# Maxima of two tiles through two banks, low weight parts from PSUM copies, and both input-gate products ahead of the sums: one change to an eight-core attention and LSTM kernel

## The chip, the cores and the metric

The kernel runs on the 8 cores of one Trainium2 chip, one image of the batch on each core. The metric is the device time in microseconds (us) of the slowest core: the median of 3 runs of the kernel before is 619.58 us (619.57 to 620.92). The cores share no data, so the time is that of the slowest core's own chain of work.

## The reference

For each image (64 x 64 positions, so 4096 tokens of 256 channels) the reference computes

```
n = layernorm(x)                                     # eps 1e-6
q, k, v = relu(n Wq + bq), relu(n Wk + bk), relu(n Wv + bv)     # 32 wide
x = x + relu(softmax(q k^T) v Wo + bo)               # 4096 x 4096 scores
t = layernorm(x)                                     # eps 1e-5
# LSTM-like recurrence over the batch's tokens; one chain per image, h = c = 0 at the start
i, o = sigmoid(t U_i + h V_i + b_i), sigmoid(t U_o + h V_o + b_o)
g = tanh(t U_c + h V_c + b_c)
c = h * c + i * g ;  h = o * tanh(c)
out = x + h
```

The forget gate does not enter the result: the new cell takes the old cell times the old hidden state. All products that need fp32 accuracy are made of f16 parts: a matrix is split into a high part and a low part (value minus high part), and high x high, low x high and high x low are added in PSUM.

## The kernel before

**Tiling.** The 4096 tokens of an image are cut into 64 segments of 64 tokens. All 64 segments run side by side as columns of one recurrence of 112 steps: 48 warm-up steps and 64 that count. Tiles of 128 tokens (32 of them) hold two steps each. At the end the kernel compares the states at the segment borders.

**Stages.** (1) The first stage (to about 67 us) normalises and turns x and makes keys, queries and values, in 8 groups of 512 tokens. (2) The middle stage goes over 32 tiles of queries (`u`) and for each over 8 chunks of 512 keys (`c`). One (u, c) is a slot, and every engine has a `slot(u, c)` function that lists what it does in it. (3) The end stage holds the last recurrence steps: 58 to 61 whole, and 62 to 111 (50 steps) in two halves of the 256 channels (`halved_products` L1209, `halved_step` L684), each half with its own semaphores (`first`, `second`).

**A slot.** TensorE makes the scores of the next chunk (L1097), the score maximum product for a chunk 12 slots ahead (`peak`, L1079 to L1082, row L1081), and mixes the probabilities of the chunk two slots back with the values (L1108 and L1117). ScalarE takes the exponential twice (L907 in f32, L901 in f16), GpSimd subtracts the two (L359), and VectorE reads each peak product into a maximum (`read_peak`, L525 to L527). Tile 1's peaks come in the last steps of the first stage (chunks 0 to 3) and in slots (0, 0) to (0, 3), tile 2's in slots (0, 4) to (1, 3), and so on. One PSUM bank, `peak_ps`, takes all of them: a peak product waits until VectorE has read the one before (`wait(pe, peak_read, ...)`, L1080). At c = 4, VectorE makes a tile's maximum (`maximum`, L529 to L539), at c = 6 TensorE turns it (`turn_max`, L1084 to L1089, which also waits for `t_ready` of the tile two back, given by L618), and ScalarE copies it (L895). The next tile's scores need it.

**Set-up of the recurrence.** In the slots of tiles 0 and 1, VectorE and ScalarE also prepare the recurrence's weights (`recurrence_setup`, L498 to L522). `state_peaks` (L444 to L450) finds the largest weights, `spread_tops` and TensorE's `turn_tops` and `turn_tops_back` (L1287, L1292) spread them over the partitions, `spans` and `factors` make powers of two of them with a root by GpSimd in between (L335), `scale_out_bias` (L438) scales a bias row, `scale_bias` and `split_bias` (L468 to L479) scale and split the gates' bias. ScalarE writes the high parts of the weights V and U, three matrices each (`high_V`, L868, in slots (0, 3) to (0, 5); `high_U`, L873, in slots (1, 0) to (1, 2)). VectorE writes the low parts by multiplying the raw weights again and subtracting the high part (`low_V`, L484, and `low_U`, L489, all operands in SBUF; slots (0, 5), (1, 1), (1, 2) and (1, 3) to (1, 5)). The recurrence's first products, in slot (2, 5), wait for the last of them (`weights_ready`, L1177).

**Order.** Each engine runs its own queue in the order written; between engines there are only semaphores. Nothing is scheduled at run time.

**Halved steps of the end stage.** Per step and half k, VectorE's `cell_half` (L663 to L670) multiplies input gate and candidate (`i_g`, L666), then adds the old cell term (`two_c`, L670). ScalarE takes the tanh (L942), and `high_half` (L672) makes the new hidden state's high part (L674) and the state in f32 (L675), `low_half` the low part (L679). TensorE multiplies: first half's high part, second half's high part, then the low parts (L1211), the output gate (L1233), and input products of later steps (L1168).

Of the kernel before, what the change touches and what calls it, by code (L numbers as in the profile page):

```python
# [7 lines left out]
def metaformer_layer(nc, x, Wq, bq, Wk, bk, Wv, bv, Wo, bo,  # L8
# [18 lines left out]
    P = 128  # L27
# [29 lines left out]

    LEAD = 4
# [12 lines left out]
    with ctx:  # L71
# [3 lines left out]
        def sem(name):  # L75
# [71 lines left out]
        peaks_ready, tops_turned, tops_spread, tops_back, var_scaled, wo_ready, conv_ready, weights_ready = (  # L147
            sem("peaks_ready"), sem("tops_turned"), sem("tops_spread"), sem("tops_back"), sem("var_scaled"), sem("wo_ready"), sem("conv_ready"), sem("weights_ready"))
        V_high, U_high, edge_rows = sem("V_high"), sem("U_high"), sem("edge_rows")
# [31 lines left out]

        def wait(eng, s, value):

            if value > 0:
                eng.wait_ge(s, value)
# [192 lines left out]
        def _(dve):  # L378
# [102 lines left out]
            def low_V(g):  # L481
                dve.wait_ge(V_high, g + 1)
                cols = slice(g * C, (g + 1) * C)
                V.scalar_tensor_tensor(V_lo[:, :, cols], V_raw[:, :, g, :], halves[g] * 0.5 * Z, V_hi[:, :, cols], ALU.mult, ALU.subtract)  # L484

            def low_U(g):
                dve.wait_ge(U_high, g + 1)
                cols = slice(g * C, (g + 1) * C)
                last = V.scalar_tensor_tensor(U_lo[:, :, cols], U_raw[:, :, g, :], U_by[:, g:g + 1], U_hi[:, :, cols], ALU.mult, ALU.subtract)  # L489
                if g == 2:  # L490
                    last.then_inc(weights_ready, 1)
# [6 lines left out]
            def recurrence_setup(u, c):  # L498

                if u == 0:  # L500
                    if c < 3:
                        state_peaks(c)
                    if c == 3:
                        spread_tops(misc, 4, 2)
                    if c == 4:
                        spans()
                    if c == 5:
                        scale_out_bias()
                        low_V(0)
                    if c == 6:  # L510
                        factors()
                    if c == 7:
                        scale_bias()
                if u == 1:
                    if c == 0:
                        split_bias()
                    if c in (1, 2):
                        low_V(c)
                    if c in (3, 4, 5):
                        low_U(c - 3)  # L520
                    if c == 6:
                        first_state()  # L522


            def read_peak(u, c):  # L525
                dve.wait_ge(peak_scored, CHUNKS * u + c + 1)
                V.tensor_reduce(chunk_max[:, c:c + 1], (peak_ps if u else first_peak_ps)[:, :], AX.X, ALU.max).then_inc(peak_read, 1)  # L527
# [309 lines left out]
        def _(act):  # L837
# [27 lines left out]
            def high_V(g):  # L865
                if g == 0:
                    act.wait_ge(l_loaded, 16 * 9)
                A.activation(V_hi[:, :, g * C:(g + 1) * C], V_raw[:, :, g, :], ACT.Copy, scale=(0.25, 0.5, 0.25)[g] * Z).then_inc(V_high, 1)  # L868
# [84 lines left out]
            def slot(u, c):  # L953
# [5 lines left out]
                if (u, c) in ((0, 3), (0, 4), (0, 5)):  # L959
                    high_V(c - 3)  # L960
                if (u, c) in ((1, 0), (1, 1), (1, 2)):
                    high_U(c)
# [63 lines left out]
        def _(pe):  # L1026
# [52 lines left out]
            def peak(u, c):  # L1079
                wait(pe, peak_read, CHUNKS * u + c)  # L1080
                E.matmul((peak_ps if u else first_peak_ps)[:, :], queries[:, u * P:(u + 1) * P], keys[:, c * CH:(c + 1) * CH],  # L1081
# [92 lines left out]
            def inputs_ig(t, which=range(IG)):  # L1174

                if t == 0:
                    pe.wait_ge(weights_ready, 1)  # L1177
# [236 lines left out]
```

## Time and profile before

| | us |
|---|---|
| median of 3 runs, slowest core | 619.58 |
| the profiled execution, its own time | 620.34 |
| its span, slowest core (core 2) | 618.5 |
| spans of the 8 cores | 614.9 to 618.5 |
| TensorE busy in the span | 538.2 |
| VectorE busy | 504.1 |
| ScalarE busy | 456.3 |
| GpSimd busy | 367.5 |

The profiled execution's time is its span and 1.84 us around it. It lies 0.76 us above the median of the runs. The page's strip of 40 slices shows all engines loosely used up to about slice 7 (some 110 us) with a granted TensorE clock of half to full, and TensorE at 90% or more of nearly every slice behind it. Busy times of TensorE overlap, since matmuls are pipelined: starts, not durations, say how fast they go.

### The profile page before, as it was taken

The numbers are of one execution on the slowest core, as the hardware profiler recorded it, in microseconds if no ns is written. First come the engines' busy times: TensorE is split into PE (matmuls) and PEld (weight loads), VectorE is DVE, ScalarE is ACT, GpSimd is POOL, SyncE is SP. The second block draws the span as 40 slices with busy tenths as digits, with TensorE's granted clock in tenths as the row PEclk, the third lists the DMA queues.
The fourth block names the chain that finished last, engine by engine and source line by source line (L and its number), as shares of the span: only waits on it lengthen the run. The fifth ranks groups of instructions, "written<-read, shape, count | busy, mean of one in ns | idle before, by whom it ended". The sixth has DMA issues, their size and how long they took to land.

```text
span 618.5 us, 25879 instructions; the slowest of 8 cores (614.9 to 618.5 us)
## 1 busy us (share of the span) xinstructions
PE 538.2 (87%) x10325; PEld 465.1 (75%) x10325; DVE 504.1 (81%) x1834; ACT 456.3 (74%) x1187; POOL 367.5 (59%) x404
## 2 busy tenths in 40 slices
PE   0688565899999999999999999999987999999994
PEld 0465243688878878887887888888787899999993
DVE  3797489778888888888888888899866798888885
ACT  2599365889998998999899899989985444445442
POOL 7265454888888888888888888888884000000000
PEclk9999666899999999999999999999989999999997
DMA  7900000000000000000000000000000121111111
GB/s 153 240 7 2 2 1 0 3 3 3 4 3 2 3 4 2 4 2 3 4 3 2 4 3 3 4 2 3 3 3 3 36 55 30 33 33 30 29 28 29
DMA packets 12812, 12.03 MB, mean 19 GB/s; under 512 B 2705, under 2 KB 12690, under 8 KB 12690
## 3 DMA queue, kind: packets, MB, share of 16 engines
q1 hardware_dynamic: 12258, 10.33, 7.3%
q8 instruction: 83, 1.36, 0.9%
q14 instruction: 39, 0.32, 0.2%
q10 hardware_dynamic: 432, 0.02, 0.0%
HBM read 6.15 MB, written 4.19 MB: 17 GB/s over the span
## 4 chain that ended last, share of the span: by engine, by line
PE 72%; DVE 14%; ACT 6%; issue 4%; POOL 1%; DMA 1%; ACTq 1%; DVEq 0%; POOLq 0%
PE bank L1168 20%; PE bank L1081 11%; DVE chunk_max L527 9%; PE bank L1097 7%; PE bank L1188 7%; PE bank L1211 6%; PE bank L1233 6%; PE bank L1108 4%; PE bank L1117 3%; PE bank L1032 2%; PE bank L1133 2%; ACT g_n L879 1%; PE bank L1140 1%; PE bank L1248 1%; DMA bqk_raw<-in_L_conv_bk_dram 1%
## 5 line engine op out<-in xcount | busy, mean ns | idle before, releaser
L359 POOL TENSOR_TENSOR probs_lo<-probs,probs_hi 128x512 f16<-128x512 f32 x256 | 292.4, 1162 | 64.1 <-ACT probs_hi L901 63.1
L527 DVE TENSOR_REDUCE chunk_max<-bank 128x1 f32<-128x512 f32 x256 | 175.7, 686 | 34.7 <-PE bank L1081 31.3
L907 ACT ACTIVATE probs<-bank 128x512 f32<-128x512 f32 x256 | 152.8, 597 | 9.8 <-PE bank L1097 8.1
L901 ACT ACTIVATE probs_hi<-bank 128x512 f16<-128x512 f32 x256 | 153.4, 599 | 0.0
L1081 PE MATMUL bank<-keys,queries 128*128 128x512 f16 x256 | 102.5, 401 | 34.1 <-DVE chunk_max L527 29.9
L1168 PE MATMUL bank<-l_lo,U_hi 128*128 128x128 f16 x672 | 131.9, 220 | 0.0
L1168 PE MATMUL bank<-l_hi,U_hi 128*128 128x128 f16 x672 | 131.9, 220 | 0.0
L1168 PE MATMUL bank<-l_hi,U_lo 128*128 128x128 f16 x672 | 131.6, 220 | 0.0
L1097 PE MATMUL bank<-queries,keys 128*128 128x128 f16 x1024 | 102.3, 224 | 0.8 <-ACT probs_hi L901 0.7
L1108 PE MATMUL bank<-vals,probs_hi 128*128 128x66 f16 x1024 | 75.9, 197 | 0.0
L1168 PE MATMUL bank<-ones,bias_parts 128*128 128x128 f16 x336 | 74.0, 220 | 0.0
L1108 PEld LDWEIGHTS bank<-vals,probs_hi 128*128 128x128 f16 x1024 | 62.3, 100 | 15.3 <-issue 3.2
L1168 PEld LDWEIGHTS bank<-l_hi,U_hi 128*128 128x128 f16 x672 | 66.0, 98 | 10.0
L1168 PEld LDWEIGHTS bank<-l_lo,U_hi 128*128 128x128 f16 x672 | 66.0, 98 | 0.0
L1168 PEld LDWEIGHTS bank<-l_hi,U_lo 128*128 128x128 f16 x672 | 66.0, 98 | 0.0
L1117 PE MATMUL bank<-vals,probs_lo 128*128 128x33 f16 x1024 | 65.4, 178 | 0.1
L1097 PEld LDWEIGHTS bank<-queries,keys 128*128 128x128 f16 x1024 | 63.3, 99 | 2.7 <-ACT probs_hi L901 1.0
L1081 PEld LDWEIGHTS bank<-keys,queries 128*128 128x128 f16 x256 | 25.2, 98 | 51.7 <-DVE chunk_max L527 45.1
L937 ACT ACTIVATE t_ig<-bank 128x128 f32<-128x128 f32 x100 | 22.3, 275 | 51.1 <-PE bank L1211 51.1
L1233 PE MATMUL bank<-h_lo,V_hi 128*128 128x64 f16 x448 | 50.9, 193 | 0.0
L1233 PE MATMUL bank<-h_hi,V_hi 128*128 128x64 f16 x448 | 50.8, 193 | 0.0
L1233 PE MATMUL bank<-h_hi,V_lo 128*128 128x64 f16 x448 | 50.8, 192 | 0.0
(200 smaller groups left out, 1434.4 us busy)
## 6 DMA issues: line engine op xcount, KB each, us to landing
x_all<-in_x_dram SPq DMA_DIRECT2D x16, 256.0 KB, 9.0
out_dram<-y_out SPq DMA_DIRECT2D x64, 64.0 KB, 2.1
V_raw<-in_L_ffn_V_i_dram SPq DMA_DIRECT2D x1, 256.0 KB, 9.1
U_raw<-in_L_ffn_U_i_dram SPq DMA_DIRECT2D x1, 256.0 KB, 8.6
V_raw<-in_L_ffn_V_c_dram SPq DMA_DIRECT2D x1, 256.0 KB, 7.8
U_raw<-in_L_ffn_U_c_dram SPq DMA_DIRECT2D x1, 256.0 KB, 7.8
V_raw<-in_L_ffn_V_o_dram SPq DMA_DIRECT2D x1, 256.0 KB, 7.1
U_raw<-in_L_ffn_U_o_dram SPq DMA_DIRECT2D x1, 256.0 KB, 7.0
```

What stands on the lines that cost most here:

```text
L359: pool.tensor_tensor(probs_lo[:, k % PARTS, :], probs[:, k % FULL, :], probs_hi[:, k % PARTS, :], ALU.subtract).then_inc(low_done, 1)
L527: V.tensor_reduce(chunk_max[:, c:c + 1], (peak_ps if u else first_peak_ps)[:, :], AX.X, ALU.max).then_inc(peak_read, 1)
L901: A.activation(probs_hi[:, k % PARTS, :], score_ps[k % 2][:, :], ACT.Exp, bias=LN_SHIFT, scale=score_scale).then_inc(high_done, 1)
L907: A.activation(probs[:, k % FULL, :], score_ps[k % 2][:, :], ACT.Exp, bias=LN_SHIFT, scale=score_scale).then_inc(exp_done, 1)
L1081: E.matmul((peak_ps if u else first_peak_ps)[:, :], queries[:, u * P:(u + 1) * P], keys[:, c * CH:(c + 1) * CH], start=True, stop=True).th ...
L1097: last = E.matmul(score_ps[c % 2][:, j * P:(j + 1) * P], keys[:, c * CH + j * P:c * CH + (j + 1) * P], queries[:, u * P:(u + 1) * P], star ...
L1108: last = E.matmul(mix_ps[:, 0:2 * VW], probs_hi[:, k % PARTS, part], vals[:, t, :], start=t == 0, stop=False, skip_group_check=True)
L1117: last = E.matmul(mix_ps[:, 0:VW], probs_lo[:, k % PARTS, part], vals[:, t, 0:VW], start=False, stop=t == TILES - 1, skip_group_check=True)
L1168: E.matmul(area, a, b, start=k in (0, IG) or halved and k == PRODUCTS, stop=False, skip_group_check=True)
L1188: return E.matmul(gate_area(m, j)[:, n % PER, :], w[:, c, j * P:(j + 1) * P], h[:, c, :], start=False, stop=False, skip_group_check=True)
L1211: return E.matmul(half_area(m, j)[:, n % PER, :], w[:, c, j * P:(j + 1) * P], h[:, c, :], start=False, stop=False, skip_group_check=True)
L1233: return E.matmul(gate_area(m, j)[:, n % PER, :], w[:, c, j * P:(j + 1) * P], h[:, c, :], start=False, stop=False, skip_group_check=True)
```

## The change

- **Peaks.** The peaks of tiles 1 and 2 now use two banks in turn: odd chunks go to `z_ig[1]`, a bank of the recurrence that is idle then. From chunk 2 of tile 1 on, a peak waits for the read of the one two before, not of the one before. From tile 3 on all is as it was.
- **Low parts.** ScalarE makes each scaled weight matrix twice: the f16 high part as before, and the same product in f32 into a PSUM bank (`z_o` or `z_ig[0]` in turn). VectorE's low part is now one subtraction of the high part from that bank. ScalarE waits, before it writes a bank again, until the low part two before has been made. One semaphore, `low_parts_done`, replaces `weights_ready`; the first recurrence products wait for all 6.
- **Places.** `high_V` moves to slots (0, 1), (0, 4), (0, 6), `high_U` to (1, 1), (1, 2), (1, 3). On VectorE, everything in `recurrence_setup` is given a new slot, as the diff shows; the last low part comes in slot (2, 1).
- **End stage.** In a halved step VectorE makes the input-gate products of both halves and then both sums, where it made product and sum of the first half and then of the second.

```diff
+    HIGH_V_AT, HIGH_U_AT = ((0, 1), (0, 4), (0, 6)), ((1, 1), (1, 2), (1, 3))
...
+        def scaled_part(k):
+            return (z_o, z_ig[0])[k % 2][:, 0:2 * C].rearrange("p (c n) -> p c n", c=KC)
...
+        def peak_bank(u, c):
+            if u == 0:
+                return first_peak_ps
+            return z_ig[1] if u < LAG and c % 2 else peak_ps
...
             def low_V(g):
-                V.scalar_tensor_tensor(V_lo[:, :, cols], V_raw[:, :, g, :], halves[g] * 0.5 * Z, V_hi[:, :, cols], ALU.mult, ALU.subtract)
+                V.tensor_tensor(V_lo[:, :, cols], scaled_part(g), V_hi[:, :, cols], ALU.subtract).then_inc(low_parts_done, 1)
...
             def recurrence_setup(u, c):
-                if u == 0:
-                    if c < 3:
-                        state_peaks(c)
-                    if c == 3:
-                        spread_tops(misc, 4, 2)
-                    if c == 4:
-                        spans()
-                    if c == 5:
-                        scale_out_bias()
-                        low_V(0)
-                    if c == 6:
-                        factors()
-                    if c == 7:
-                        scale_bias()
-                if u == 1:
-                    if c == 0:
-                        split_bias()
-                    if c in (1, 2):
-                        low_V(c)
-                    if c in (3, 4, 5):
-                        low_U(c - 3)
-                    if c == 6:
-                        first_state()
+                if (u, c) == (0, 0):
+                    state_peaks(0)
+                    state_peaks(1)
+                if (u, c) == (0, 1):
+                    state_peaks(2)
+                if (u, c) == (0, 3):
+                    spread_tops(misc, 4, 2)
+                    spans()
+                    scale_out_bias()
+                if (u, c) == (0, 4):
+                    low_V(0)
+                if (u, c) == (0, 6):
+                    factors()
+                    low_V(1)
+                if (u, c) == (0, 7):
+                    low_V(2)
+                if (u, c) == (1, 1):
+                    scale_bias()
+                    low_U(0)
+                if (u, c) == (1, 3):
+                    split_bias()
+                if (u, c) == (1, 6):
+                    low_U(1)
+                if (u, c) == (1, 7):
+                    first_state()
+                if (u, c) == (2, 1):
+                    low_U(2)
...
             def cell_half(k, sig, count):
                 V.scalar_tensor_tensor(i_g[:, part], t_ig[:, part], 1.0, t_ig[:, S + k * SEGS:S + (k + 1) * SEGS],
                                        ALU.add, ALU.mult).then_inc(sig.i_g_ready, 1)
+
+            def sum_half(k, sig, count):
+                part = slice(k * SEGS, (k + 1) * SEGS)
                 dve.wait_ge(sig.i_g_ready, count)
                 dve.wait_ge(sig.hc_ready, count)
                 V.tensor_tensor(two_c[:, k, :], i_g[:, part], hc[:, k, :], ALU.add).then_inc(sig.c_ready, 1)
...
                 for k, sig, count in pair:
                     cell_half(k, sig, count)
+                for k, sig, count in pair:
+                    sum_half(k, sig, count)
...
             def high_U(g):
                 if g == 0:
                     act.wait_ge(var_scaled, 1)
-                A.activation(U_hi[:, :, g * C:(g + 1) * C], U_raw[:, :, g, :], ACT.Copy, scale=U_by[:, g:g + 1]).then_inc(U_high, 1)
+                wait(act, low_parts_done, 3 + g - 1)
+                A.activation(U_hi[:, :, g * C:(g + 1) * C], U_raw[:, :, g, :], ACT.Copy, scale=U_by[:, g:g + 1])
+                A.activation(scaled_part(3 + g), U_raw[:, :, g, :], ACT.Copy, scale=U_by[:, g:g + 1]).then_inc(U_high, 1)
...
             def peak(u, c):
-                wait(pe, peak_read, CHUNKS * u + c)
+                wait(pe, peak_read, CHUNKS * u + c - (1 if 0 < u < LAG and CHUNKS * u + c > CHUNKS + 1 else 0))
```

`low_U` and `high_V` change in the same way as `low_V` and `high_U`.

## Rows read from the trace of the kernel before

**Rows 1.** Busy time by engine in stretches: start:end, length, PE, PEld, DVE, ACT, POOL, PEclk.

```profile
70.00:76.00 6.00, 3.74 (x15) 1.42 (x15) 2.77 (x4) 2.25 (x5) 1.15 (x1) 0.50 0.00 0
76.00:86.10 10.10, 6.57 (x56) 4.22 (x54) 7.39 (x19) 6.35 (x13) 3.59 (x4) 0.50 0.00 0
86.10:107.40 21.30, 11.04 (x120) 7.60 (x118) 20.76 (x37) 11.65 (x25) 13.59 (x12) 0.66 0.00 1
...
505.30:604.40 99.10, 99.10 (x2329) 96.87 (x2325) 87.12 (x503) 48.05 (x201) 0.00 (x0) 1.00 0.13 31
```

**Rows 2.** The chain that ended last, 86.1 to 107.4 us, its shares by line.

```profile
by line: DVE chunk_max L527 27.6%; DVE V_lo L484 11.1%; DVE bias_parts L479 9.1%; issue 8.6%; DVE U_lo L489 7.8%; PE bank L1081 5.8%; DVE Wo_x L438 5.1%; DVE max_cols L538 4.7%; DVE bias_raw L472 4.3%; DVE bias_parts L478 4.1%; DVE bank L61
```

**Rows 3.** Timeline of VectorE: start, duration, operation, [idle before, releaser].

```profile
76.05 0.69 DVE L527 TENSOR_REDUCE chunk_max<-bank 128x1 f32<-128x512 f32 x1 [0.70 <-PE bank L1081]
...
82.29 0.69 DVE L527 TENSOR_REDUCE chunk_max<-bank 128x1 f32<-128x512 f32 x1 [1.32 <-PE bank L1081]
...
104.14 1.64 DVE L489 SCALAR_TENSOR_TENSOR U_lo<-U_raw,U_by,U_hi 128x512 f16<-128x512 f32 x1
...
106.64 0.73 DVE L489 SCALAR_TENSOR_TENSOR U_lo<-U_raw,U_by,U_hi 128x512 f16<-128x512 f32 x1
108.20 0.69 DVE L527 TENSOR_REDUCE chunk_max<-bank 128x1 f32<-128x512 f32 x1 [0.83 <-PE bank L1081]
```

**Rows 4.** Timeline of GpSimd, three subtractions in one row.

```profile
101.86 3.38 POOL L359 TENSOR_TENSOR probs_lo<-probs,probs_hi 128x512 f16<-128x512 f32 x3 [3.38 <-ACT probs_hi L901]
```

**Rows 5.** VectorE by line, 70 to 110 us: count, then busy us, mean ns, idle before.

```profile
L527 DVE TENSOR_REDUCE chunk_max<-bank 128x1 f32<-128x512 f32 x20 | 13.7, 686 | 7.4 <-PE bank L1081 7.1
L489 DVE SCALAR_TENSOR_TENSOR U_lo<-U_raw,U_by,U_hi 128x512 f16<-128x512 f32 x3 | 3.1, 1040 | 0.0
L484 DVE SCALAR_TENSOR_TENSOR V_lo<-V_raw,V_hi 128x512 f16<-128x512 f32 x3 | 3.0, 1010 | 0.1
...
L438 DVE TENSOR_SCALAR Wo_x<-Wo_x,qkv_by 1x256 f32<-1x256 f32 x1 | 1.1, 1077 | 0.0
```

**Rows 6.** VectorE by line, 20 to 66 us: the subtraction with one PSUM operand.

```profile
L563 DVE TENSOR_TENSOR g_lo<-bank,g_hi 128x512 f16<-128x512 f32 x14 | 8.9, 678 | 2.3 <-ACT g_hi L850 2.3
```

**Rows 7.** ScalarE by line, 70 to 110 us.

```profile
L907 ACT ACTIVATE probs<-bank 128x512 f32<-128x512 f32 x17 | 10.1, 597 | 8.7 <-PE bank L1097 7.8 <-POOL probs_lo L359 0.7
...
L873 ACT ACTIVATE U_hi<-U_raw,U_by 128x512 f16<-128x512 f32 x3 | 2.2, 724 | 1.4 <-DVE var_by L464 1.4
L868 ACT ACTIVATE V_hi<-V_raw 128x512 f16<-128x512 f32 x3 | 1.9, 625 | 0.0
```

**Rows 8.** Timeline of TensorE: the turn of tile 2's maximum.

```profile
106.86 0.45 PE L1089 MATMUL bank<-ident,max_cols 128*128 128x128 f32 x1 [2.56 <-DVE x_all L618]
```

**Rows 9.** Timeline of VectorE in one halved step of the end stage.

```profile
549.73 0.22 DVE L670 TENSOR_TENSOR two_c<-i_g,hc 128x64 f32<-128x64 f32 x1
549.87 0.22 DVE L666 SCALAR_TENSOR_TENSOR i_g<-t_ig 128x64 f32<-128x64 f32 x1
550.13 0.22 DVE L670 TENSOR_TENSOR two_c<-i_g,hc 128x64 f32<-128x64 f32 x1
550.28 0.22 DVE L674 SCALAR_TENSOR_TENSOR h_hi<-t_o,t_c 128x64 f16<-128x64 f32 x1
...
550.67 0.23 DVE L674 SCALAR_TENSOR_TENSOR h_hi<-t_o,t_c 128x64 f16<-128x64 f32 x1
```

**Rows 10.** ScalarE in the same step: both halves' gate tanh.

```profile
549.16 0.45 ACT L937 ACTIVATE t_ig<-bank 128x128 f32<-128x128 f32 x2 [0.99 <-PE bank L1211]
```

**Rows 11.** Timeline of TensorE in the same step.

```profile
550.70 0.19 PE L1211 MATMUL bank<-h_hi,V_lo 128*128 128x64 f16 x1
...
550.90 0.19 PE L1211 MATMUL bank<-h_hi,V_hi 128*128 128x64 f16 x1
550.96 0.20 PE L1211 MATMUL bank<-h_hi,V_lo 128*128 128x64 f16 x1
...
551.23 0.43 PE L1211 MATMUL bank<-h_lo,V_hi 128*128 128x64 f16 x8
```

More of the change, by code:

```diff
@@ L146, in metaformer_layer @@
         span_ready, roots_ready = sem("span_ready"), sem("roots_ready")
-        peaks_ready, tops_turned, tops_spread, tops_back, var_scaled, wo_ready, conv_ready, weights_ready = (
-            sem("peaks_ready"), sem("tops_turned"), sem("tops_spread"), sem("tops_back"), sem("var_scaled"), sem("wo_ready"), sem("conv_ready"), sem("weights_ready"))
-        V_high, U_high, edge_rows = sem("V_high"), sem("U_high"), sem("edge_rows")
+        peaks_ready, tops_turned, tops_spread, tops_back, var_scaled, wo_ready, conv_ready = (
+            sem("peaks_ready"), sem("tops_turned"), sem("tops_spread"), sem("tops_back"), sem("var_scaled"), sem("wo_ready"), sem("conv_ready"))
+        V_high, U_high, low_parts_done, edge_rows = sem("V_high"), sem("U_high"), sem("low_parts_done"), sem("edge_rows")
         x_loaded = [sem(f"x_loaded{g}") for g in range(GROUPS)]
@@ L488, in low_U @@
                 cols = slice(g * C, (g + 1) * C)
-                last = V.scalar_tensor_tensor(U_lo[:, :, cols], U_raw[:, :, g, :], U_by[:, g:g + 1], U_hi[:, :, cols], ALU.mult, ALU.subtract)
-                if g == 2:
-                    last.then_inc(weights_ready, 1)
+                V.tensor_tensor(U_lo[:, :, cols], scaled_part(3 + g), U_hi[:, :, cols], ALU.subtract).then_inc(low_parts_done, 1)
             def first_state():
@@ L498, in recurrence_setup @@
             def recurrence_setup(u, c):
[L500 to L522 removed]
+                if (u, c) == (0, 0):
[25 more added lines that the diff above has]
+                    low_U(2)
             def read_peak(u, c):
                 dve.wait_ge(peak_scored, CHUNKS * u + c + 1)
[L527 removed]
+                V.tensor_reduce(chunk_max[:, c:c + 1], peak_bank(u, c)[:, :], AX.X, ALU.max).then_inc(peak_read, 1)
             def maximum(u):
@@ L867, in high_V @@
                     act.wait_ge(l_loaded, 16 * 9)
-                A.activation(V_hi[:, :, g * C:(g + 1) * C], V_raw[:, :, g, :], ACT.Copy, scale=(0.25, 0.5, 0.25)[g] * Z).then_inc(V_high, 1)
+                wait(act, low_parts_done, g - 1)
+                A.activation(V_hi[:, :, g * C:(g + 1) * C], V_raw[:, :, g, :], ACT.Copy, scale=(0.25, 0.5, 0.25)[g] * Z)
+                A.activation(scaled_part(g), V_raw[:, :, g, :], ACT.Copy, scale=(0.25, 0.5, 0.25)[g] * Z).then_inc(V_high, 1)
             def high_U(g):
@@ L958, in slot @@
                 exp_full(u, c)
[L959 to L962, printed above, removed]
+                if (u, c) in HIGH_V_AT:
+                    high_V(HIGH_V_AT.index((u, c)))
+                if (u, c) in HIGH_U_AT:
+                    high_U(HIGH_U_AT.index((u, c)))
                 exp_high(u, c)
@@ L1079, in peak @@
             def peak(u, c):
-                wait(pe, peak_read, CHUNKS * u + c)
-                E.matmul((peak_ps if u else first_peak_ps)[:, :], queries[:, u * P:(u + 1) * P], keys[:, c * CH:(c + 1) * CH],
+                wait(pe, peak_read, CHUNKS * u + c - (1 if 0 < u < LAG and CHUNKS * u + c > CHUNKS + 1 else 0))
+                E.matmul(peak_bank(u, c)[:, :], queries[:, u * P:(u + 1) * P], keys[:, c * CH:(c + 1) * CH],
                          start=True, stop=True).then_inc(peak_scored, 1)
@@ L1176, in inputs_ig @@
                 if t == 0:
-                    pe.wait_ge(weights_ready, 1)
+                    pe.wait_ge(low_parts_done, 6)
                 pe.wait_ge(l_lo_done, min(t, TILES - 1) + 1)
```

## The prediction

> **What bounds the kernel now.** I read the strip of 40 slices first: the engines are loose between the end of the first stage and about 110 us, and TensorE is dense behind that. So I took the stretches next [rows 1]. From 70 to 76 us VectorE works 2.77 of 6 us, from 76 to 86.1 us 7.39 of 10.1, and from 86.1 to 107.4 us 20.76 of 21.3, at a TensorE clock of half and two thirds. No other engine comes near in that last stretch (TensorE 11.04, ScalarE 11.65, GpSimd 13.59). The chain of the same stretch is made of VectorE's lines: maxima, low parts, bias parts [rows 2]. So VectorE sets the pace of the set-up. Before 86 us it is the single peak bank: a read takes 0.69 us, and 0.70 us of waiting for the next product stands ahead of it, 1.39 us a slot [rows 3]. In the end stage TensorE is busy for 99.10 of 99.10 us [rows 1], but starts show small holes: the second half's first product starts at 550.96, 0.06 behind its forerunner at 550.90, where starts before it are 0.20 / 7 = 0.029 apart [rows 11]. It waits for the high part that VectorE began at 550.67 and that took 0.23 [rows 9].
>
> What lies between (120 to 505 us) is not touched and just moves with the front.
>
> **The start, part by part.** My milestone is the read at 108.20 [rows 3]. It stands behind the turn of tile 2's maximum, which waited 2.56 us for VectorE's x_all [rows 8]; before it VectorE has everything of slots (0, 0) to (1, 5) to do.
>
> 1. *Two banks, first peaks.* The reads of chunks 2 and 3 of tile 1 and of slot (0, 0) each had 0.70 of wait ahead (one row stands for all [rows 3]). The product now runs beside the read. 3 x 0.70 = 2.1; TensorE's score products lie between the last two, so I take 1.9 (bounds 1.4 and 2.1).
> 2. *Waits between 76 and 86.1 us.* VectorE idles 10.1 - 7.39 = 2.7 us there [rows 1], 1.32 of it ahead of 82.29 [rows 3]: TensorE stood at the turn of the weights' tops, waiting for `state_peaks`, with the peak product behind it. `state_peaks` now ends in slot (0, 1), and the work put into slots (0, 3) and (0, 4) fills later gaps. A wait of about 0.6 ahead of the read in (0, 3) and 0.4 for the turn back stay. Saved 1.7 (bounds 0 and 2.7).
> 3. *Low parts.* Six cost VectorE 3 x 1.010 + 3 x 1.040 = 6.15 us [rows 5]. The new form, one PSUM operand and one f16 operand in SBUF, has its like in L563: 0.678 [rows 6]. Four of six now stand ahead of the milestone: 2.71, saved 3.4. Bounds: 1.0 each, as now, saves 2.1; at 0.6 each it saves 3.8. The rows show why the old form varies: 1.64 at 104.14 while GpSimd subtracts until 105.24, 0.73 at 106.64 with GpSimd idle [rows 3, 4].
> 4. *The bias row L438* takes 1.08 for 256 elements beside GpSimd's work [rows 5]; in slot (0, 3) GpSimd has run out of chunks. Saved 0.5 (0 to 0.9). The other set-up operations cost what they did; where they meet GpSimd changes by chance.
> 5. *ScalarE's copies.* Three more of 0.625 and three of 0.724, 4.05 us in all [rows 7]. No row has ScalarE going from SBUF to PSUM at this size; I take the same times, with 0.5 and 0.9 as bounds. It has 21.3 - 11.65 = 9.7 us free in the last stretch [rows 1]. But three copies come in consecutive slots (1, 1) to (1, 3): each slot then has 2 x 0.597 + 2 x 0.724 = 2.64 us of it, 7.9 in three, ahead of `exp_high`, which the next scores and TensorE's queue behind them wait for. VectorE has as much in these slots: three reads 2.06, a low part 0.68, and the bias lines, 4.3 + 4.1 + 9.1% of 21.3 = 3.7 plus part of the issue time [rows 2]. So ScalarE ties with VectorE; I charge 0.8 (0 to 2). ScalarE's new waits for `low_parts_done`: at (0, 6) it may stand some 0.5 us for the low part of (0, 4), with `exp_high` and the copy of the maximum (L895) behind it, and VectorE has `factors` and a low part to do meanwhile. The old stall of ScalarE for `var_by`, 1.4 us [rows 7], goes, but was hidden.
> 6. *The turn of tile 2's maximum.* From 106.86 [rows 8] to the read at 108.20 pass 1.34 us, of which VectorE filled all but 0.83 with a low part. That part is now elsewhere: charge 0.6 (0.5 to 0.8).
>
> Sum to the milestone: 1.9 + 1.7 + 3.4 + 0.5 - 0.8 - 0.6 = 6.1. Walking all slots with these durations puts the read at 101.4 to 102.1, so 6.1 to 6.8. Two low parts come behind it, 2 x 0.678 = 1.36, into slots with waits left in them: charge 0.5 (0 to 1.36). **Start: 5.6 us saved**; it depends on VectorE being as full as now, and if the bounds went together it would be 1 to 9. What is late next is ScalarE in (1, 1) to (1, 3), then the slot time of GpSimd (3.38 / 3 = 1.13 [rows 4]).
>
> On point 3, the Trainium skill (page "SBUF — State Buffer", section "Who interferes with whom") says that a VectorE instruction with two SBUF inputs and a GpSimd instruction that reads SBUF exclude each other for the whole instruction, and that one with at most one SBUF input outside the two-port modes does not contend. By it 0.678 holds beside GpSimd too; if the new form stalled as the old one does, about 0.35 each, the sum would be 1.4 less. The trace agrees for the old form (1.64 against 0.73 [rows 3, 4]).
>
> A rule against the change: "VectorE: DVE Perf Modes", section on the TRN2 errata, in the Trainium skill, gives a PSUM source a fixed cost of 120 cycles and an SBUF source one of 58, which at 0.96 GHz is an estimated 0.065 us more a copy, 0.4 us for six. The rows have it the other way round, 0.678 from PSUM and 0.73 from SBUF [rows 3, 6], and I go by them.
>
> **The end stage, 50 steps.** Before: product 0.14 ahead of the next start, then a sum that waits for its own product. Second product at 549.87, second sum at 550.13, 0.26 later because it depends on it; independent operations start 0.14 apart (549.73 to 549.87) [rows 9]. Now the second product goes ahead of the first sum: both gate tanh end by 549.16 + 0.45 = 549.61 [rows 10], so it starts at 549.64, the first sum at 549.78 (0.05 later than 549.73), the second at 549.92 (0.21 sooner). Tanh of the first half: 0.05 later, so its high part at 550.33 instead of 550.28, done at 550.55, and TensorE asks for it at 550.70: hidden, with 0.15 of slack left. The second tanh is then held by the first one on ScalarE, and its high part by VectorE's two operations of the first half (0.14 each): 550.33 + 0.28 = 550.61 instead of 550.67. So high and low parts of the second half come 0.06 sooner. TensorE's holes: 0.03 at 550.96, and 0.03 at 551.23 (from 550.96, eight starts at 0.029 give 551.19 to 551.20) [rows 11]; the step that follows has about 0.02. That is 0.08 for two steps, 25 times: 2.0; something stays, I take **1.8 us** (0 to 3.5).
>
> **Sum.** 5.6 + 1.8 = 7.4. The profiled execution has a span of 618.5 and 1.84 around it, 620.34 in all: 620.34 - 7.4 = 612.9. It lay 0.76 above the median; the median becomes 619.58 - 7.4 = **612.2 us**.
>
> **Rivals.**
> - *Only VectorE's shortened work counts.* In the full stretch it is 97% busy [rows 1], so a second bank may bring nothing, its waits coming back elsewhere (ScalarE's copies held up scores). Then 6.15 - 4.07 = 2.1 from the low parts and 1.8 from the end: 615.7. For it: ScalarE's tie. Against: the 3.2 + 2.7 us of idle before 86 us [rows 1]. 0.14.
> - *More waits go.* All idle of points 1 and 2, no charge in 5: 2.1 + 2.7 + 3.8 + 0.9 - 0.6 = 8.9, and 2 from the end: 608.7. 0.08.
> - *The change doesn't do what it says, and the clock decides.* TensorE's queue is in order: where the score ahead of a peak waits for `exp_high`, a free bank changes nothing; at half clock the slots behind the milestone are longer. Some 7 us would have to be lost that way for the 7.4 to vanish: 619.2. 0.04.
> - *Slower: the first half of the end stage becomes its bound.* If the second gate product waits longer than I think, the first sum waits with it, and TensorE stops at 550.70. The slack is 0.20 now; each further 0.1 us costs 50 x 0.1 = 5 us. It decides from a delay of 0.20 + 5.6 / 50 = 0.31 us a step. At 0.40: 50 x 0.20 - 5.6 = 4.4 slower, 624.0. Against: both gate tanh are one pair 0.45 long [rows 10]. 0.05.
>
> **Numbers.** Forecast 0.69, own range 609 to 615.5; rivals as above. The range for 8 of 10 is 608.5 to 616. Under 0.3% (1.9 us) a measurement of this kernel cannot tell a change from none. Faster by more than that: 0.69 + 0.14 + 0.08 = 0.91; same 0.04; slower 0.05.
>
> **What would show it.** Reads in the first slots about 0.7 to 1 us apart, not 1.39; low parts at 0.68 with no 1.5 among them; VectorE's idle in the set-up mostly gone; the milestone near 102 us; after it every distance as before, to the end stage. There, second sums 0.14 behind first ones, not 0.40, and starts 0.03 apart where 0.06 stood. Wrong would be: low parts over 1 us beside GpSimd, ScalarE full in (1, 1) to (1, 3) with TensorE waiting for L901 over 2 us in all, or a first high product in the end stage that waits for VectorE.

## The result: 8.4 us faster, and the profile after

The changed kernel takes 611.81 us (median of 4 runs, 611.33 to 612.28), against 620.25 us for the kernel before in the same comparison (4 runs). The ratio is 0.9864, with a 95% interval of 0.9845 to 0.9882. Forecast were 612.2 us and 7.4 us of gain. Ratios leave out the executions in which a die had a lower granted clock from start to end and a time some per cent longer.

The first stage differs from core to core and from run to run by one or two us, so the comparison by stage starts behind it. On each core I read four marks from VectorE's timeline: its first maximum over 8 chunks (`neg_max`, L531 before, L544 after), the second and the last addition to `x_all` (L618, L631), and the end of the span. "Set-up" is from the first mark to the second, "front and middle" from the first to the third, "end" from the third to the end of the span. Each number is the median of the 8 cores.

| | set-up | front and middle | end | time, us |
|---|---|---|---|---|
| before | 48.2 | 407.0 | 141.6 | 620.25 |
| changed | 43.4 | 401.5 | 137.8 | 611.81 |
| difference | 4.8 | 5.6 | 3.8 | 8.4 |

The parts add up to 9.4, not 8.4, since the time is that of the slowest core with its first stage. The slowest cores of the two profiled executions differ by 618.5 - 609.5 = 9.0: 6.2 in front and middle and 3.8 in the end are gained, and 1.0 is lost ahead of the first mark, which lies at 68.1 and 68.2 us by the medians of the cores.

The strip of the page looks as it did. What moved can be seen in stretches. The slowest core is now core 6, whose first stage ends 0.98 us later than core 2's did before (read at 69.06 in place of 68.08), so its stretches are cut 1 us later. Busy time by engine in stretches of the changed kernel, columns as in [rows 1]:

```profile
71.00:77.00 6.00, 4.24 (x19) 1.69 (x19) 4.53 (x8) 3.62 (x8) 1.15 (x2) 0.50 0.00 0
77.00:87.10 10.10, 7.32 (x68) 5.43 (x68) 8.75 (x24) 7.10 (x14) 6.31 (x6) 0.50 0.00 0
87.10:102.00 14.90, 8.99 (x95) 6.64 (x96) 12.89 (x30) 12.36 (x26) 11.20 (x9) 0.73 0.00 1
...
88.00:98.00 10.00, 7.33 (x74) 5.35 (x72) 8.47 (x14) 10.00 (x22) 6.79 (x7) 0.68 0.01 2
```

VectorE works 4.53 us of the first 6, not 2.77, and 8.75 of the next 10.1, not 7.39 [rows 1]. The full stretch of 21.3 us has become one of 14.9 in which VectorE (12.89) and ScalarE (12.36) are nearly equal. Within it, from 88 to 98 us, ScalarE is busy all the time (10.00) and VectorE is not (8.47). The chain that ended last, 86.2 to 94.2 us, its shares by line:

```profile
by line: ACT probs L929 23.1%; ACT U_hi L894 16.0%; issue 14.4%; ACT probs_hi L923 14.0%; POOL probs_lo L370 12.6%; ACT bank L888 7.3%; ACT bank L895 7.3%; ACT queries L917 3.4%; ACT mix_q L933 1.6%; POOLq L190 0.7%; ACTq L190 0.4%
```

No VectorE line is in it. In the kernel before, VectorE's lines made up the chain of the same part of the work [rows 2]; now ScalarE's do, for these 8 us.

Timeline of VectorE of the changed kernel at the places of [rows 3]:

```profile
69.06 0.69 DVE L540 TENSOR_REDUCE chunk_max<-bank 128x1 f32<-128x512 f32 x1 [2.63 <-PE bank L1103]
...
72.85 2.08 DVE L540 TENSOR_REDUCE chunk_max<-bank 128x1 f32<-128x512 f32 x3 [0.77 <-PE bank L1103]
75.09 0.69 DVE L540 TENSOR_REDUCE chunk_max<-bank 128x1 f32<-128x512 f32 x1 [0.16 <-PE bank L1103]
...
82.56 0.38 DVE L449 TENSOR_SCALAR Wo_x<-Wo_x,qkv_by 1x256 f32<-1x256 f32 x1
...
83.42 1.02 DVE L551 SCALAR_TENSOR_TENSOR max_cols<-neg_max,max_hi 128x1 f32<-128x1 f32 x1
...
103.19 0.69 DVE L540 TENSOR_REDUCE chunk_max<-bank 128x1 f32<-128x512 f32 x1 [1.48 <-PE bank L1103]
```

Three reads now run without a gap (2.08 us for three), and the read of slot (0, 0) has 0.16 us of wait ahead of it, not 0.70 [rows 3]. The milestone of the forecast, the read of slot (1, 6), comes 103.19 - 69.06 = 34.1 us after the read at 69.06; it was 108.20 - 68.08 = 40.1. That is 6.0 less on the slowest cores. From the first mark to this read the medians of the 8 cores are 38.2 and 33.5, 4.7 less: core 2 of the kernel before is one of three cores whose set-up took 0.8 to 1.2 us longer than that of the others.

The low parts, VectorE by line in 70 to 112 us:

```profile
L495 DVE TENSOR_TENSOR V_lo<-bank,V_hi 128x512 f16<-128x512 f32 x3 | 2.0, 682 | 0.0
L500 DVE TENSOR_TENSOR U_lo<-bank,U_hi 128x512 f16<-128x512 f32 x3 | 2.0, 677 | 0.0
```

0.68 us each, beside GpSimd or not; before they took 1.01 and 1.04 [rows 5].

In the end stage, the chain of the changed kernel in four halved steps (start, length, what):

```profile
532.28 0.70 PE bank L1233 x24
532.98 0.35 PE bank L1255 x12
533.33 1.32 PE bank L1190 x22
534.65 0.72 PE bank L1233 x24
535.37 0.35 PE bank L1255 x12
535.72 0.25 PE bank L1270 x2
535.97 1.12 PE bank L1190 x20
537.09 0.70 PE bank L1233 x24
```

and the same of the kernel before, from its chain between 520 and 530 us:

```profile
523.75 0.75 PE bank L1211 x24
...
524.86 1.33 PE bank L1168 x22
526.18 0.80 PE bank L1211 x24
...
528.69 0.75 PE bank L1211 x24
```

The pieces left out of the second list are equal too, so all are as long as they were but one: the 24 products with the hidden state (L1211 before, L1233 after) take 0.70 and 0.72, not 0.75 and 0.80. Two steps last 537.09 - 532.28 = 4.81 us and lasted 528.69 - 523.75 = 4.94: 0.13 us, 25 times, is 3.3 of the 3.8 us. Over the 43 to 46 halved steps of each core that the chain shows, the group takes 0.773 us on average before and 0.705 now, on all 8 cores: 50 x 0.068 = 3.4 us.

### The profile page after: what moved, and what is told of

Its sections match the earlier page's. It is cut to its first block, busy times and chain, and to the rows that moved or that the text cites. A ratio compares the mean times of both kernels' runs of the same rounds, so it can differ in the third digit from the quotient of the medians.

```text
span 609.5 us, 25886 instructions; the slowest of 8 cores (606.7 to 609.5 us)
## 1 busy us (share of the span) xinstructions
PE 533.8 (88%) x10325; PEld 463.3 (76%) x10325; DVE 492.5 (81%) x1834; ACT 453.8 (74%) x1193; POOL 367.4 (60%) x404
## 4 chain that ended last, share of the span: by engine, by line
PE 72%; DVE 13%; ACT 6%; issue 4%; POOL 2%; DVEq 0%; POOLq 0%; ACTq 0%
PE bank L1190 21%; PE bank L1103 11%; DVE chunk_max L540 8%; PE bank L1119 7%; PE bank L1210 7%; PE bank L1255 6%; PE bank L1233 6%; PE bank L1130 4%; PE bank L1139 3%; PE bank L1155 2%; PE bank L1054 2%; PE bank L1111 1%; PE bank L1162 1%; PE bank L1270 1%; ACT g_n L901 1%
```

## The experiments

Times by stage are taken as above. Four kernels with the changed kernel's front (the changed one, end_delay, early19, early18) have set-ups of 43.2 to 43.4 us but front-and-middle sums of 400.9 to 402.1, and the kernel before and the one with the end's order alone, which share a front, have 48.2 and 48.6, 407.0 and 407.6. So a difference under 0.5 us of set-up, or under about 1 us of front and middle, is not told from none. The cores of one kernel differ more, by 1.2 us (before) and 1.4 us (changed) in the set-up.

### The end's order alone

```diff
 # the kernel before
+                for k, sig, count in pair:
+                    sum_half(k, sig, count)
```

> The kernel before with nothing but the new order of the end stage (both gate products, then both sums). Theory A (all the small holes of TensorE behind hidden-state parts close): the last stretch, from the last x_all addition to the end, goes from 141.6 us (median of the cores) to 137.8, as in the changed kernel, and the time is 3.8 us below before, about 616. Theory B (my forecast, only the part of the holes that VectorE's 0.06 us covers): 1.8 us, about 618. If the end stage's gain needed the changed front in some way, nothing: 620.

617.8 us, ratio 0.9954 (0.994 to 0.9968). Set-up 48.6, front and middle 407.6, end 138.1. The front is as before, the end 3.5 us shorter. By the stage, theory A: the end's gain stands by itself, and is 3.5 of the 3.8 us. The group of 24 products takes 0.705 us on average here too. The whole time can't tell the theories apart: 2.9 us below before by the ratio, with an interval of 2.0 to 3.7.

### One bank again

```diff
 # the changed kernel
-            return z_ig[1] if u < LAG and c % 2 else peak_ps
+            return peak_ps
...
-                wait(pe, peak_read, CHUNKS * u + c - (1 if 0 < u < LAG and CHUNKS * u + c > CHUNKS + 1 else 0))
+                wait(pe, peak_read, CHUNKS * u + c)
```

> The changed kernel with one peak bank again (each peak waits for the read before it); places, PSUM copies and end order stay. Theory A (the banks bring what the first slots' 0.70 us waits and the later single-bank waits are worth): the set-up from tile 0's maximum to the second x_all addition, 43.4 us in the changed kernel and 48.2 before, is 2 to 3 us longer than changed, about 46; total about 614.3. Theory B (VectorE is full anyway and the bank is nearly free of effect): under 0.7 us longer, 612. Theory C (all of the set-up's gain is the banks): 48, total 616.5.

613.19 us, ratio 0.9896 (0.9867 to 0.9924). Set-up 45.4, 2.0 more than changed. VectorE's timeline has the old rhythm again, 1.39 us a read:

```profile
73.42 0.69 DVE L540 TENSOR_REDUCE chunk_max<-bank 128x1 f32<-128x512 f32 x1 [0.70 <-PE bank L1103]
74.81 0.69 DVE L540 TENSOR_REDUCE chunk_max<-bank 128x1 f32<-128x512 f32 x1 [0.70 <-PE bank L1103]
76.20 0.69 DVE L540 TENSOR_REDUCE chunk_max<-bank 128x1 f32<-128x512 f32 x1 [0.70 <-PE bank L1103]
```

Theory A, at its lower end, by the set-up; the interval of the whole time overlaps that of the changed kernel.

### Low parts from SBUF, no copies

```diff
 # the changed kernel
-                V.tensor_tensor(V_lo[:, :, cols], scaled_part(g), V_hi[:, :, cols], ALU.subtract).then_inc(low_parts_done, 1)
+                V.scalar_tensor_tensor(V_lo[:, :, cols], V_raw[:, :, g, :], halves[g] * 0.5 * Z, V_hi[:, :, cols], ALU.mult, ALU.subtract).then_inc(low_parts_done, 1)
...
-                wait(act, low_parts_done, g - 1)
...
-                A.activation(scaled_part(g), V_raw[:, :, g, :], ACT.Copy, scale=(0.25, 0.5, 0.25)[g] * Z).then_inc(V_high, 1)
 # U in the same way
```

> The changed kernel with the low parts made from the raw weights in SBUF as before and without ScalarE's six copies and its waits; places, two banks and end order stay. Theory A (the old form stands behind GpSimd's work about half of the time, 0.35 us each, and ScalarE gets 4 us back which it does not need): set-up 1 to 2 us longer than the changed kernel's 43.4, total about 613.3. Theory B (ScalarE's copies are the bound in slots (1, 1) to (1, 3)): set-up the same or up to 1.5 us shorter, total 610.5 to 612.

614.47 us, ratio 0.991 (0.9891 to 0.993). Set-up 44.9 (1.5 more), front and middle 403.7 (2.2 more), end 138.0. Theory A.

### The new places alone

Both edits above in the changed kernel; the end's order stays.

> The changed kernel with one bank and with the low parts from SBUF without copies: only the new places of the set-up's operations, and the new end order, are left. Theory A (banks and copies carry the set-up's 4.8 us): set-up about 47, total about 615.5. Theory B (the new places carry it): set-up 44 to 45, total about 613.

617.64 us, ratio 0.9957 (0.9944 to 0.997). Set-up 48.5, front and middle 407.4, end 137.9. With the end's 3.5 to 3.8 us taken off, this is the kernel before: moving the set-up's operations brings nothing by itself. Theory A, and further than it went: I had expected 47.

### Copies that nobody reads

Low parts from SBUF, but ScalarE's six copies and its waits stay.

> The changed kernel with the low parts made from SBUF as before, while ScalarE still makes its six PSUM copies and keeps its waits. The copies are read by nobody. The changed kernel's set-up is 43.4 us (median of the cores, from tile 0's maximum to the second x_all addition), without copies and with SBUF low parts it was 44.85. Theory A (GpSimd's and VectorE's mutual exclusion is the whole gain of the PSUM form, and ScalarE's copies are hidden): 44.9 again, and the SBUF low parts show again near 1.0 us each on average with some above 1.4. Theory B (the copies cost ScalarE's queue and so the set-up about 0.8, as I forecast): 45.6 or more.

One run: set-up 45.0, front and middle 403.8, end 138.3. Without the copies they were 44.9, 403.7 and 138.0, so no cost of the copies shows here. VectorE by line in the same kernel:

```profile
L495 DVE SCALAR_TENSOR_TENSOR V_lo<-V_raw,V_hi 128x512 f16<-128x512 f32 x3 | 3.6, 1186 | 0.0
L500 DVE SCALAR_TENSOR_TENSOR U_lo<-U_raw,U_by,U_hi 128x512 f16<-128x512 f32 x3 | 3.1, 1030 | 0.0
```

Only the form and the sources of VectorE's instruction differ from the changed kernel: 1.19 and 1.03 us against 0.68. Theory A. The form alone is not what costs: in the kernel before, the old form takes 0.67 us while GpSimd has nothing to do (its timeline [rows 4] is idle for 3.38 us up to 101.86):

```profile
99.56 0.67 DVE L484 SCALAR_TENSOR_TENSOR V_lo<-V_raw,V_hi 128x512 f16<-128x512 f32 x1
```

That VectorE's queue is longer here may hide what ScalarE's copies cost; the last experiment shows a cost of one of its waits.

### A delay in the end stage

```diff
 # the changed kernel; spare is a tile of 128 x 128 f32
+                V.memset(spare[:, :], 0.0)
                 for k, sig, count in pair:
                     sum_half(k, sig, count)
```

> The changed kernel with one more VectorE instruction (a memset of 128 x 128 f32, about 0.13 us of its queue, whose result nobody reads) between the gate products and the sums of each halved step. Theory A (the hidden state is now ready about 0.07 us before TensorE asks for the first low part, and 0.13 to 0.15 before it asks for the high parts): most of 0.13 - 0.07 = 0.06 us comes back in each of 50 steps, end 137.8 + 3 = about 141. Theory B (TensorE has wide slack now): end stays 137.8 to 138.3. Theory C (no slack at all): 50 x 0.13 = 6.5 us more, 144.

One run: end 141.4, 3.6 more; set-up 43.2. The chain has the old lengths again:

```profile
520.44 0.80 PE bank L1235 x24
...
522.95 0.76 PE bank L1235 x24
```

0.80 and 0.76, as 0.80 and 0.75 before. How late the sums become was read from one step:

```profile
521.89 0.17 DVE L706 MEMSET spare<- 128x128 f32 x1
521.97 0.29 DVE L687 TENSOR_TENSOR two_c<-i_g,hc 128x64 f32<-128x64 f32 x2
```

The first sum starts 0.08 us behind the memset. The tanh that waits for it starts 0.64 to 0.65 us behind the first gate product, 0.56 to 0.57 in the changed kernel, so 0.07 to 0.09 us of delay gets through, where 0.13 was expected. 3.6 / 50 = 0.07 us a step comes back. The end is as long as theory A says, but not by its account, which had 0.07 of slack: nearly all of the delay shows, which is theory C with a smaller delay (50 x 0.08 = 4.0). TensorE is hardly ahead of the hidden state. The whole time, 619.2 us, says nothing of this: one core's first mark came at 74.15 us, some 5 us behind the others'.

### Two banks in the old places

```diff
 # the kernel before, with the end's new order
+            return z_ig[1] if u < LAG and c % 2 else peak_ps
 # and the shorter wait in peak, as in the change
```

> The kernel before with the two peak banks and the new end order; set-up operations in their old places, low parts from SBUF. Theory A (the banks work only with the places: in the old ones VectorE is 97% busy from 86 us on, and the turn of the weights' tops holds the queue): set-up 46.5 to 47.5, against 48.2 to 48.6 before; only the first slots' 1.9 us or less is gained. Theory B (banks add their 2.0 us in any place): 46.3. Theory C (banks bring more where the low parts stand behind GpSimd, as the two undone together cost 5.1 and singly 2.0 and 1.5): 45.5 or less.

One run: set-up 45.6, front and middle 404.6, end 138.2. Against the end's order alone (48.6) the banks bring 3.0 us in the old places, 2.6 against the kernel before (48.2). Theory A (46.5 to 47.5) falls: that VectorE is 97% busy behind 86 us does not keep the banks from helping. C's 45.5 or less is the nearest, though its ground, a link to the low parts' waits for GpSimd, was not shown. With this run, the set-ups are:

| set-up, us | one bank | two banks |
|---|---|---|
| old places, SBUF low parts | 48.6 | 45.6 |
| new places, SBUF low parts | 48.5 | 44.9 |
| new places, PSUM low parts | 45.4 | 43.4 |

Banks bring 3.0, 3.7 and 2.0 (differences of unrounded medians); PSUM low parts bring 3.1 with one bank and 1.5 with two. The new places' 0.1 with one bank is nothing, their 0.7 with two is little above the noise. Undone together, the two main parts cost 5.1 us, and singly 2.0 and 1.5: 1.6 us is in neither. I read this as two cures for the same waiting, but no run shows it, and the clock is a rival. The mean granted clock of TensorE in the first 30 us behind the first mark, lowest and highest core, as a share of full speed (the rows know half, 1.2 GHz, and full, 2.4 GHz):

| mean granted clock | one bank | two banks |
|---|---|---|
| old places, SBUF low parts | 0.50 to 0.56 | 0.61 |
| new places, SBUF low parts | 0.50 to 0.56 | 0.61 to 0.67 |
| new places, PSUM low parts | 0.56 | 0.56 to 0.60 |

Where the banks brought most, the clock had also risen most. Against it: with two banks, SBUF low parts and the unread copies the clock was 0.50 to 0.59, and the set-up was 45.0 all the same. How much of each difference is the clock's stays open.

### The bias split behind the addition

```diff
 # the changed kernel
-                if (u, c) == (1, 3):
+                if (u, c) == (1, 5):
                     split_bias()
```

> The changed kernel with split_bias (two VectorE operations, 2.4 us in slot (1, 3)) moved to slot (1, 5), behind the x_all addition, where VectorE idles 1.48 us until tile 2's maximum is turned and GpSimd has nothing to subtract. Theory A (VectorE ahead of that turn is what bounds the set-up's last third): the second x_all addition's milestone and all behind it comes 1.5 to 2 us sooner, set-up 41.5 to 42. Theory B (ScalarE's copies in (1, 1) to (1, 3) bound it): under 0.5 us, 43.

One run: set-up 42.9, front and middle 400.7. The first x_all addition comes 29.6 us after the first mark, not 31.6, as theory A says, but the second gains only 0.4, theory B's size (under 0.5). GpSimd was not idle when the split ran (VectorE's timeline):

```profile
98.89 0.58 DVE L489 CAST bias_parts<-bias_raw 64x768 f16<-64x768 f32 x1
99.50 1.80 DVE L490 TENSOR_TENSOR bias_parts<-bias_raw,bias_parts 32x768 f16<-32x768 f32 x1
101.31 0.69 DVE L540 TENSOR_REDUCE chunk_max<-bank 128x1 f32<-128x512 f32 x1
```

GpSimd subtracts from 95.67 to 100.48 and again from 100.91. The split now ends at 101.30 and the next read stands behind it. So the wait was mostly moved, not removed, and that ScalarE fills 88 to 98 us of the changed kernel fits theory B's ground too. 0.4 us is within the noise of a set-up; which of the two holds the gain down was not separated.

### One or two input products moved in the end stage

```diff
 # the changed kernel
-            EARLY = 3 * PRODUCTS - 1
+            EARLY = 3 * PRODUCTS - 2
```

> The changed kernel with one of each 28 input products of the end stage moved from the even to the odd step, ahead of the output gate's input products. In the changed kernel's trace TensorE still stands 0.14 - 0.056 = 0.085 us, once in two steps, at the first of those (538.37 to 538.51), for the output gate's tanh. Theory A (that stand is the last hole left, and the even step has 0.07 us of slack): 0.055 per two steps, 25 times, end 137.8 - 1.4 = 136.4, time about 0.2% less. Theory B (the even step's hidden state becomes late by as much): end the same, 137.8.

> The same with two products moved. Theory A: the whole stand of 0.085 goes (2.1 us in all), but the even step is 0.11 shorter than the 0.07 of slack allows, so 0.04 comes back in one of two steps: end 136.5 to 136.8, no better than with one. Theory B: 137.8 or more.

With one moved: ratio to before 0.9846 (0.982 to 0.9872), set-up 43.4, end 137.7. With two, one run: set-up 43.4, end 137.8. Theory B for both. Chain of the kernel with two moved:

```profile
523.49 0.79 PE bank L1233 x24
...
524.63 1.34 PE bank L1190 x24
525.97 0.70 PE bank L1233 x24
...
527.27 1.00 PE bank L1190 x18
528.27 0.79 PE bank L1233 x24
```

24 input products now take 1.34 where 22 took 1.32: the stand for the output gate's tanh is gone. But the hidden-state products behind 18 input products take 0.79, and two steps last 528.27 - 523.49 = 4.78, against 4.81. What is taken from one wait stands in the next.

### The changed kernel with ScalarE's third copy a slot later

Joined_b has `HIGH_V_AT` = (0, 1), (0, 4), (0, 7) and one input product moved; joined has the late bias split too.

> The changed kernel with split_bias in slot (1, 5), ScalarE's third V copy in slot (0, 7) instead of (0, 6) (it stood 1.38 us there for the bank), and one input product moved. The sum from tile 0's maximum to the last x_all addition was 401.5 us in the changed kernel and 400.7 with split_bias alone moved. Theory A (the three add): front and middle 399.5 to 400.3, end 136.4, time about 609. Theory B (ScalarE's stand was hidden by VectorE's work and the late split only moves work into the slots behind): front and middle 400.7, time about 610.

> The same with split_bias left in slot (1, 3): the third V copy in (0, 7) and one input product moved. Theory A (ScalarE's stand of 1.38 us held the next tile's scores and with them the set-up): front and middle 400.5, time 609.5 to 610. Theory B (hidden): 401.5, and only the end's 1.4 is gained, about 610.4.

Joined: ratio to before 0.9836 (0.9813 to 0.9859), set-up 42.3, front and middle 400.6, end 137.8. Joined_b: ratio 0.9832 (0.981 to 0.9854), set-up 42.0, front and middle 399.9, end 137.9. The end gains nothing, as above. The third copy's new place brings 43.4 - 42.0 = 1.4 us of set-up against the kernel with one product moved: theory A for joined_b. In both kernels a few cores are about 1.2 us quicker than the rest (changed: two at 42.1, six at 43.3 to 43.6; joined_b: three at 41.0, five at 41.8 to 42.2); like against like, the gain is about 1.2. Joined's 400.6 is theory B's number, but not by its ground, since the stand was not hidden; theory A's end of 136.4 came in neither. ScalarE's timeline at the copy, first of the changed kernel, then of joined_b:

```profile
85.67 0.63 ACT L887 ACTIVATE V_hi<-V_raw 128x512 f16<-128x512 f32 x1 [1.38 <-DVE V_lo L495]
...
87.33 0.27 ACT L917 ACTIVATE queries<-bank 32x128 f16<-32x128 f32 x1
```

```profile
84.68 0.27 ACT L917 ACTIVATE queries<-bank 32x128 f16<-32x128 f32 x1 [0.23 <-PE bank L1111]
...
85.53 0.62 ACT L887 ACTIVATE V_hi<-V_raw 128x512 f16<-128x512 f32 x1
```

L917 copies the turned maximum for the next tile's scores. It came behind the copy and comes ahead of it now, 2.65 us earlier. With the late split on top of it the set-up is 0.4 us longer, within the noise. By set-up joined_b is the best of all; its ratio's interval overlaps the changed kernel's, so the whole time does not tell them apart.

## Why the prediction was right, and where it missed

**Which engine bounds the set-up.** In the kernel before it was VectorE. In the changed kernel it is VectorE only in part: between 86.2 and 94.2 us the chain goes through ScalarE, as shown above. The 5.6 us forecast for the start are the 5.6 of front and middle, and the milestone moved by 40.1 - 34.1 = 6.0 on the slowest cores, forecast 6.1. Part of this is luck. By the medians of all cores the milestone moved by 4.7 and the set-up by 4.8; the last 0.8 of the 5.6 comes behind the set-up, where the forecast had nothing to gain, and is about as large as the noise. The whole time's 8.4 is near the forecast's 7.4 because an end stage 2.0 us better than forecast met 1.0 lost in the first stage. Point by point:

1. *First peaks, 1.9.* From the read of tile 0's last chunk to the read of slot (0, 0): 76.05 - 68.08 = 7.97 before [rows 3], 75.09 - 69.06 = 6.03 now. 1.9. One bank again gives 76.20 - 68.24 = 7.96.
2. *Waits in the second stretch, 1.7.* VectorE's idle time went from 2.71 to 10.10 - 8.75 = 1.35: 1.4.
3. *Low parts, 0.678 each.* 0.682 and 0.677. Undoing them costs 1.5 us of set-up and 2.2 of front and middle. The forecast's 3.4 to the milestone counted their shorter duration (about 1.4) and two parts put behind the milestone (2.0); the second is a loan.
4. *The bias row, 0.5.* 0.38 in place of 1.08: 0.7. More than that was given back by chance: the last operation of tile 1's maximum takes 1.02 at 83.42, where it took 0.16 before; GpSimd now works beside it.
5. *ScalarE ties with VectorE in slots (1, 1) to (1, 3), 0.8.* 12.36 against 12.89 us in 14.9, and more than a tie from 88 to 98 us (10.00 against 8.47). What that cost was not measured by itself. A wait that did cost was another: at slot (0, 6) ScalarE stood 1.38 us for the low part of (0, 4). I gave it some 0.5, saw the copy of the maximum behind it, and charged nothing, as VectorE had other work meanwhile. Moving the copy one slot brought 1.4 us. **This step failed**: the turned maximum waits in ScalarE's queue behind that copy, and the next tile's scores with it. By the medians of the cores, 4.7 in place of 6.1, the 1.4 that is missing is about this wait. That the slowest cores show 6.0 has to do with which core was the slowest before, and no term of the forecast stands for it.
6. *The turn, 0.6.* The read waits 1.48 there, not 0.83 [rows 3]: 0.65.

With ScalarE's copies in both kernels, the same low parts take 1.19 and 1.03 us on average with two SBUF inputs and 0.68 with one. The Trainium skill ("SBUF — State Buffer", "Who interferes with whom") states that a VectorE instruction with two SBUF inputs contends with a GpSimd instruction that reads SBUF, and one with at most one SBUF input, outside the two-port modes, does not; the trace agrees with both halves. On the cost of a PSUM source, the prediction took 0.73 us as the old form's time; undisturbed it also took 0.67, so the rows show the two forms equal (0.67 and 0.68) rather than the other way round. The 0.065 us a part that the prediction estimated for it does not show.

**The end stage: the term was mis-sized.** 1.8 forecast, 3.8 measured (3.5 with that edit alone). The mechanism was right: the second high part comes sooner and closes holes of 0.03 in TensorE's starts. Timeline of ScalarE, then of VectorE, in a halved step of the changed kernel:

```profile
540.16 0.45 ACT L959 ACTIVATE t_ig<-bank 128x128 f32<-128x128 f32 x2 [1.12 <-PE bank L1233]
```

```profile
540.47 0.39 DVE L679 SCALAR_TENSOR_TENSOR i_g<-t_ig 128x64 f32<-128x64 f32 x2 [0.36 <-ACT t_ig L959]
540.78 0.35 DVE L686 TENSOR_TENSOR two_c<-i_g,hc 128x64 f32<-128x64 f32 x2
541.32 0.22 DVE L690 SCALAR_TENSOR_TENSOR h_hi<-t_o,t_c 128x64 f16<-128x64 f32 x1 [0.18 <-ACT t_c L964]
...
541.59 0.22 DVE L690 SCALAR_TENSOR_TENSOR h_hi<-t_o,t_c 128x64 f16<-128x64 f32 x1
```

The two high parts start 541.59 - 541.32 = 0.27 apart, as the forecast's 0.28, and were 0.39 apart [rows 9]. Behind the start of the gate tanh the second one comes 541.59 - 540.16 = 1.43 us, where it came 550.67 - 549.16 = 1.51 [rows 9, 10]: 0.08 sooner, forecast 0.06. The miss is in the size of the holes: 0.08 for two steps, from single rows, where the groups of 24 show 0.13 to 0.14. The eight low products stand in one row, and that row is 0.43 long before [rows 11] and, in the changed kernel:

```profile
542.20 0.40 PE L1233 MATMUL bank<-h_lo,V_hi 128*128 128x64 f16 x8
```

In the steps around it the row is 0.42 long before and 0.40 or 0.41 now. So one more hole, of 0.01 to 0.03, lay inside it in each step, which I take to be ahead of the second half's low part: an estimate of 0.5 to 1.5 us in 50 steps. With the forecast's 2.0 that is 2.5 to 3.5, against 3.4 by the groups. Where the last 0.4 of the 3.8 us come from is open. The first half's slack, which I took for 0.15, was not measured by itself; the experiment with the delay showed that the step as a whole has almost none.

**The rivals.** That only VectorE's shortened work counts (615.7) fell with the one-bank run: the second bank is worth 2.0 us beside the new low parts. That more waits go (608.7) fell with point 5 and with the waits that stayed: VectorE still idles 1.47 of 6 and 1.35 of 10.1 us in the first two stretches. That the change does not do what it says (619.2) fell with the milestone; the clock's part in it is open, as said above. The slower case needed a late first sum; the products went back to back (0.39 for both) and never held it so long.

## What to carry to other kernels

Where one engine fills a set-up stretch, count its idle time and its work apart, and undo each part of a change in both states of the other: two parts of a change can overlap (here by 1.6 us), and the granted clock has to be compared along with them. When an in-order queue gets a new wait, look at everything queued behind it, the small copy that releases the next tile above all: one slot's shift was worth 1.4 us. For holes between short instructions, compare the length of the whole group in the chain (0.75 and 0.80 against 0.70), over all steps, since single rows leave out those inside a merged row.

## What the hardware showed that I had not expected

- An operation of 128 x 1 elements with two SBUF inputs can be as slow beside GpSimd as a large one: 1.02 us at 83.42, where it takes 0.16 at 70.23 with GpSimd idle. It ends at 84.44, when the first of two GpSimd subtractions is over (83.27 and half of 2.27):

```profile
83.27 2.27 POOL L370 TENSOR_TENSOR probs_lo<-probs,probs_hi 128x512 f16<-128x512 f32 x2
```

- ScalarE's copy into PSUM in f32 is no dearer than that into SBUF in f16. By line in the changed kernel, 70 to 104 us:

```profile
L894 ACT ACTIVATE U_hi<-U_raw,U_by 128x512 f16<-128x512 f32 x3 | 2.3, 767 | 0.0
L895 ACT ACTIVATE bank<-U_raw,U_by 128x512 f32<-128x512 f32 x3 | 2.2, 737 | 0.0
L887 ACT ACTIVATE V_hi<-V_raw 128x512 f16<-128x512 f32 x3 | 1.9, 627 | 1.4 <-DVE V_lo L495 1.4
L888 ACT ACTIVATE bank<-V_raw 128x512 f32<-128x512 f32 x3 | 1.8, 586 | 0.0
```

- Behind a memset of 128 x 128 f32 that is 0.17 us long the next VectorE instruction starts after 0.08, and what waits for that instruction came 0.07 to 0.09 later than without the memset.
